# Histogram rows and one-hot destinations cut as bits out of words, keys built first, two evictions per group moved to VectorE

### What is the reference?

```
def gcn_conv(x, W, b, src, dst, n):
    h = x @ W
    s, d = concat(src, arange(n)), concat(dst, arange(n))
    deg = segment_sum(ones, d, n)
    dis = rsqrt(deg)
    return segment_sum(h[s] * (dis[s] * dis[d])[:, None], d, n) + b
g = relu(gcn_conv(service_emb, W1, b1, src, dst, 6250))
g = gcn_conv(g, W2, b2, src, dst, 6250)
y = concat([user_emb[user_idx], g[context_idx].reshape(512, 96)], axis=1) @ fc_W + fc_b
```

### Which lines change?

- A histogram row is no longer one compare-and-multiply per word. Four words per edge hold a one in one of eight places (`bit4`, made by six VectorE instructions per side, twelve in all); eight instructions per batch shift all four words at once and mask two bits of each byte. Rows go from 116 to 128 columns, batches from 142 to 130 edges (12 batches, not 11).
- The destination one-hots of a group are cut the same way out of `bit32`: eight shift-and-mask instructions per half in place of one product. Source one-hots stay.
- A one is now the fp8 number 2, so the scales 0.5 become 0.25 and the evictions multiply by 0.5.
- Pairs 5 and 18 of every group but the first are evicted by VectorE.
- Most constants are built at a late turn of the sort; the keys take six instructions instead of eight (pads not counted), and GpSimd's pads and table come after the first stages.

```diff
-LOW, HIGH, HW, LW = 64, 100, 25, 16
-BCOL = 142
+LOW, HIGH, HW = 64, 100, 25
+ROWS = 128
+BCOL = 130
-UNITS = LW + 13
-ROWS = 4 * UNITS
+UNITS = 8
+VECTOR_PAIRS = (5, 18)
+TWOS = 0x40404040
...
+            for side, (node, at_bit) in enumerate(((dst_i, 0), (src_i, PLO))):
+                V.tensor_scalar(place_c, node, 26 - at_bit, 3 << 26, ALU.logical_shift_left, ALU.bitwise_and)
+                V.tensor_scalar(mid_c, node, 21 - at_bit, 7 << 23, ALU.logical_shift_left, ALU.bitwise_and)
+                link(V.tensor_scalar(half_c, node, 5 + at_bit, 1, ALU.arith_shift_right, ALU.bitwise_and))
+                link(V.scalar_tensor_tensor(out=place_c, in0=place_c, scalar=float(ONE_BITS), in1=mid_c, op0=ALU.add, op1=ALU.add))
+                for half in range(2):
+                    ins = V.scalar_tensor_tensor(out=bit4[:, 2 * side + half, :], in0=half_c, scalar=float(half), in1=place_c.bitcast(F32),
+                                                 op0=ALU.is_equal, op1=ALU.mult)
...
-                    ins = V.scalar_tensor_tensor(out=rows32[n % BUFS][:, u, 0:c1 - c0], in0=code[:, c0:c1], scalar=float(value),
-                                                 in1=one.bitcast(F32)[:, c0:c1], op0=ALU.is_equal, op1=ALU.mult)
+                    ins = V.tensor_scalar(rows32[n % BUFS][:, u, :, 0:c1 - c0], bit4[:, :, c0:c1].bitcast(I32), abs(6 - u), TWOS,
+                                          ALU.logical_shift_left if u <= 6 else ALU.arith_shift_right, ALU.bitwise_and)
...
-                for s in range(2):
-                    ins = V.tensor_tensor(oh32[h][s][:, 0:(b - a) * 32].rearrange("p (n v w) -> p n v w", w=8, v=4),
...
+                V.tensor_tensor(src32[h][:, 0:n * 32].rearrange("p (n v w) -> p n v w", w=8, v=4),
...
+                for i in range(8):
+                    ins = V.tensor_scalar(dst32[h][:, i, :, 0:n], bit32[:, :, a:b].bitcast(I32), abs(6 - i), TWOS,
+                                          ALU.logical_shift_left if i <= 6 else ALU.arith_shift_right, ALU.bitwise_and)
                 ins.then_inc(hot_ready, 1)
+
+            def evict(g, k):
+                gp, n0 = pairs_before(g) + k, k * PAIR
...
+                dve.wait_ge(filled, gp + 1)
+                V.tensor_scalar(adj8[g % SLOTS][:, n0 * P:(n0 + PAIR) * P], pp[gp % 3][:, 0:PAIR * P], 0.5, None, ALU.mult, saturate=False).then_inc(evicted_v, 1)
...
                 if g + 1 < NG:
                     one_hots(g + 1, 0)
+                if g:
+                    evict(g, VECTOR_PAIRS[1])
...
                 if g + 1 < NG:
                     one_hots(g + 1, 1)
+                    evict(g + 1, VECTOR_PAIRS[0])
...
-                    ins = MM(pp[gp % 3][:, (n - n0) * P:(n - n0 + 1) * P], oh8[h][0][:, n - a, :], oh8[h][1][:, n - a, :], start=True, stop=True)
+                    ins = MM(pp[gp % 3][:, (n - n0) * P:(n - n0 + 1) * P], src8[h][:, n - a, :], dst8[h][:, :, n - a, :], start=True, stop=True)
```

More of the change, by code:

```diff
@@ L12 @@
 U16 = mybir.dt.uint16
+U32 = mybir.dt.uint32
 ALU = mybir.AluOpType
@@ L67 @@
 LAG = 3
+VECTOR_PAIRS = (5, 18)
 TURN_X, COPY_X, LINEAR_X = 19, 20, 23
 ONE8 = 0x42600000
+ONE_BITS = 0x3F800000
+TWOS = 0x40404040
 SLOT_BYTES = NH * GC * P
@@ L128, in first_half, with by_vector @@
     return tiles_of(g) // 2 // PAIR * PAIR
+def by_vector(g, k):
+    return g > 0 and k in VECTOR_PAIRS
 def pairs_before(g):
@@ L170, in gcn_kernel @@
         bit_i = sb("bit_i", [P, PLO], I32)
+        guard_i = sb("guard_i", [P, 1], I32)
+        unit_key = sb("unit_key", [P, NH], F32)
         sign = sb("sign", [P, PLO], F32)
@@ L179, in gcn_kernel @@
         same_bf = sb("same_bf", [P, NH], BF16)
-        octal = sb("octal", [P, 2 * NH * GC, 8], I16)
+        octal = sb("octal", [P, NH * GC, 8], I16)
         zero_row = sb("zero_row", [1, BANK], BF16)
@@ L223, in gcn_kernel @@
         adj8 = [at(o, SLOT_BYTES, FP8) for o in adj_at]
-        oh32 = [[at(h * OH_HALF + s * OH_SIDE, OH_SIDE, I32) for s in range(2)] for h in range(2)]
-        oh8 = [[at(h * OH_HALF + s * OH_SIDE, OH_SIDE, FP8).rearrange("p (n c) -> p n c", c=P) for s in range(2)] for h in range(2)]
+        src32 = [at(h * OH_HALF, OH_SIDE, I32) for h in range(2)]
+        src8 = [at(h * OH_HALF, OH_SIDE, FP8).rearrange("p (n c) -> p n c", c=P) for h in range(2)]
+        dst32 = [at(h * OH_HALF + OH_SIDE, OH_SIDE, I32).rearrange("p (k i n) -> p i k n", k=4, i=8) for h in range(2)]
+        dst8 = [at(h * OH_HALF + OH_SIDE, OH_SIDE, FP8).rearrange("p (w n j) -> p w n j", w=32, j=4) for h in range(2)]
         o = ADJ0 + SLOTS * SLOT_BYTES
         NT = NH * GC
[L228 to L231, removed]
+        octets = at(o, 8 * NT * 2, BF16).rearrange("p (n w) -> p n w", w=8)
+        o += 8 * NT * 2
+        quads = at(o, 4 * NT * 2, BF16).rearrange("p (v n) -> p v n", v=4)
+        o += 4 * NT * 2
+        bit32 = at(o, 4 * NT * 4, U32).rearrange("p (v n) -> p v n", v=4)
+        o += 4 * NT * 4
         code = at(o, NT * 4, I32)
         o += NT * 4
[L234 to L243, removed]
+        mid_i, top_i, one_i, place_i, mid_d, top_d = (at(o + k * NT * 4, NT * 4, I32) for k in range(6))
+        o += 6 * NT * 4
+        mid_16 = at(o, 2 * NT * 2, I16).rearrange("p (n k) -> p n k", k=2)
+        o += 2 * NT * 2
         gath = at(o, RING * 2 * P * 4, F32).rearrange("p (k q t) -> p k q t", k=RING, q=NQ2)
@@ L265, in gcn_kernel @@
         assert FREE <= SAME0 + SLOT_BYTES
-        dst_i, src_i, key_i = (at(k * TB, TB, I32) for k in range(3))
-        one_l, lo_q, one_s = dst_i, key_i, at(3 * TB, TB, I32)
+        bit4 = at(0, 4 * TB, U32).rearrange("p (k n) -> p k n", k=4)
         o = 4 * TB
@@ L273, in gcn_kernel @@
         rows_at, cols_at = [o, FREE, FREE + ROWS_B + COLS_B], [o + ROWS_B, FREE + ROWS_B, o + ROWS_B + COLS_B]
-        assert o + ROWS_B + 2 * COLS_B <= KEYS0 and FREE + 2 * ROWS_B + COLS_B <= X0_AT
+        assert o + ROWS_B + 2 * COLS_B + 2 * TB <= KEYS0 and FREE + 2 * ROWS_B + COLS_B <= X0_AT
         X_T = at(rows_at[BUFS - 1], BANK * 4, F32)
-        rows32 = [at(k, ROWS_B, I32).rearrange("p (w n) -> p w n", n=BMAX) for k in rows_at]
+        rows32 = [at(k, ROWS_B, I32).rearrange("p (k i n) -> p i k n", k=4, n=BMAX) for k in rows_at]
         rows8 = [at(k, ROWS_B, FP8).rearrange("p (w n j) -> p w n j", n=BMAX, j=4) for k in rows_at]
@@ L280, in gcn_kernel @@
         high_i = at(cols_at[2], TB, I32)
+        dst_i, src_i = (at(rows_at[0] + k * TB, TB, I32) for k in range(2))
+        place_c, half_c = (at(cols_at[2] + COLS_B + k * TB, TB, I32) for k in range(2))
+        mid_c, one_s = (at(rows_at[1] + k * TB, TB, I32) for k in range(2))
+        assert 2 * TB <= ROWS_B
         assert TB <= HIGH * BMAX
@@ L327, in gcn_kernel @@
         clipped, masked, picked, fields, made1, hot_ready = map(sem, ("clipped", "masked", "picked", "fields", "made1", "hot_ready"))
-        filled, evicted, y_done, y_set, x_set, x_turned, x_copied, z_done, x_done = map(sem, ("filled", "evicted", "y_done", "y_set", "x_set", "x_turned", "x_copied", "z_done", "x_done"))
+        filled, evicted, evicted_v, y_done, y_set, x_set, x_turned, x_copied, z_done, x_done = map(sem, ("filled", "evicted", "evicted_v", "y_done", "y_set", "x_set", "x_turned", "x_copied", "z_done", "x_done"))
         blocks_zero, octal_set, w1_turned, w1_copied, w1_done, w1_set = map(sem, ("blocks_zero", "octal_set", "w1_turned", "w1_copied", "w1_done", "w1_set"))
@@ L385, in gcn_kernel, with wait_evicted @@
             assert n < BUFS or tiles_by[k] >= batch_cols(n - BUFS)[1], (k, n)
+        PAIRS = [(g, k) for g in range(NG) for k in range(pairs_of(g))]
+        def wait_evicted(eng, gp):
+            count = sum(1 for p in PAIRS[:gp + 1] if by_vector(*p) == by_vector(*PAIRS[gp]))
+            eng.wait_ge(evicted_v if by_vector(*PAIRS[gp]) else evicted, count)
         def dis_w(c, w):
@@ L436, in _ @@
             for g in range(NSPILL):
-                sp.wait_ge(evicted, pairs_before(g + 1))
+                for k in range(pairs_of(g) - 1, -1, -1):
+                    if by_vector(g, k):
+                        wait_evicted(sp, pairs_before(g) + k)
+                        break
+                wait_evicted(sp, pairs_before(g + 1) - 1)
                 sp.dma_start(spill[g, :, 0:tiles_of(g) * P], at(adj_at[g % SLOTS], tiles_of(g) * P, U8)).then_inc(spilled[g % SLOTS], 16)
@@ L483, in _ @@
             nc.gpsimd.memset(W2b[:], 0.0).then_inc(blocks_zero, 1)
+            pool.wait_ge(sorted_to, 2)
             for pad in cols_pad:
@@ L486, in _ @@
             ins.then_inc(pads_zero, 1)
-            iota(octal[:], [[0, 2 * NH * GC], [1, 8]], 0, 0).then_inc(octal_set, 1)
+            iota(octal[:], [[0, NH * GC], [1, 8]], 0, 0).then_inc(octal_set, 1)
             pool.wait_ge(clamped, 1)
@@ L604, in _ @@
                     n0, n1 = k * PAIR, min((k + 1) * PAIR, tiles_of(g))
-                    act.wait_ge(filled, gp + 1)
```

(137 more changed lines are left out.)

### What does the profiler show before the change?

The page is one execution under the profiler, slowest core; times in us unless marked ns, Lnnn a source line. Parts: engine busy times, 40 slices in busy tenths (PEclk is TensorE's granted clock), DMA queues, the critical chain, the costliest instruction groups (busy, mean ns, idle before and its releaser), DMA issues.

```text
span 892.2 us, 21426 instructions
## 1 busy us (share of the span) xinstructions
PE 606.0 (68%) x9442; PEld 558.2 (63%) x9442; DVE 724.4 (81%) x1287; ACT 522.5 (59%) x717; POOL 192.1 (22%) x128
## 2 busy tenths in 40 slices
PE   0430663666555664303999888898899899999698
PEld 0330663656455664202898888888898888989443
DVE  9999899999999987986999999999999521111186
ACT  0695778886886711112899999899999920000000
POOL 3000000020000000038666666555620000000310
PEclk9756876886877786556999999999999999999799
DMA  5000000000000000021244444424330089978177
GB/s 111 0 1 0 1 1 0 2 4 1 1 1 1 1 1 1 0 61 44 57 176 168 165 164 167 170 110 152 121 131 3 2 343 387 357 279 298 13 289 290
DMA packets 28223, 90.88 MB, mean 102 GB/s; under 512 B 18493, under 2 KB 20414, under 8 KB 25566
## 3 DMA queue, kind: packets, MB, share of 16 engines
q1 hardware_dynamic: 16126, 74.66, 21.5%
q0 software_dynamic: 3648, 6.69, 3.4%
q10 hardware_dynamic: 8352, 8.11, 2.6%
HBM read 45.29 MB, written 44.16 MB: 100 GB/s over the span
## 4 chain that ended last, share of the span: by engine, by line
DVE 62%; PE 22%; issue 7%; ACT 6%; POOL 1%; DMA 1%; DVEq 0%; SPq 0%; POOLq 0%; ACTq 0%
DVE arena L917 13%; DVE arena L729 13%; DVE arena L730 12%; PE pp L1206 11%; PE pp L1320 5%; DVE arena L719 5%; PE pp L1133 3%; DVE arena L906 3%; ACT arena L606 2%; DVE arena L903 2%; ACT arena L549 2%; DVE arena L872 2%; POOL arena L503 1%; DVE arena L877 1%; DVE arena L894 1%
## 5 line engine op out<-in xcount | busy, mean ns | idle before, releaser
L606 ACT ACTIVATE arena<-pp 128x1024 fp8e4<-128x1024 f32 x307 | 281.4, 1123 | 40.4 <-PE pp L1190 39.8
L503 POOL DMA_INDIRECT arena<-ordered_keys,window x98 | 167.8, 1713 | 291.8 <-DMA ordered_keys<-arena 193.2
L1190 PE MATMUL pp<-arena 128*128 128x128 fp8e4 x2401 | 190.6, 224 | 37.8 <-DVE arena L917 34.6
L549 ACT ACTIVATE arena<-arena,neg_word 128x568 fp8e4<-128x568 bf16 (+1 forms) x275 | 183.7, 769 | 0.0
L1190 PEld LDWEIGHTS pp<-arena 128*128 128x128 fp8e4 x2401 | 145.8, 101 | 49.4 <-issue 22.1
L917 DVE TENSOR_TENSOR arena<-arena 128x3072 int32<-128x3072 bf16 (+3 forms) x52 | 165.7, 3229 | 0.1
L1206 PE MATMUL psY<-arena 128*128 128x96 bf16 x2401 | 153.5, 208 | 2.4 <-ACT y_s L587 1.8
L1133 PE MATMUL pp<-ident,arena 128*128 128x128 f32 x234 | 51.7, 408 | 133.7 <-DVE arena L730 133.7
L729 DVE TENSOR_TENSOR arena<-arena 128x832 f32<-128x832 f32 (+2 forms) x153 | 132.9, 869 | 7.9 <-ACT arena L565 3.9
L730 DVE TENSOR_TENSOR arena<-arena 128x832 f32<-128x832 f32 (+2 forms) x153 | 132.7, 867 | 0.0
L1133 PEld LDWEIGHTS pp<-ident,arena 128*128 128x128 f32 x234 | 45.0, 217 | 136.1 <-DVE arena L730 136.1
(11 more groups left out here) (176 smaller groups left out, 434.0 us busy)
## 6 DMA issues: line engine op xcount, KB each, us to landing
adjacency_spill<-arena SPq DMA_DIRECT2D x9, 3136.0 KB, 10.6
arena<-adjacency_spill SPq DMA_DIRECT2D x9, 3136.0 KB, 11.5
out_dram<-arena SPq DMA_DIRECT2D x12, 512.0 KB, 2.8
out_dram<-arena ACTq DMA_DIRECT2D x8, 512.0 KB, 2.8
arena<-in_L_rec_fc_W_dram SPq DMA_DIRECT2D x1, 3125.0 KB, 11.8
arena<-in_L_rec_fc_b_dram SPq DMA_DIRECT2D x1, 3125.0 KB, 12.5
out_dram<-arena ACTq DMA_DIRECT2D x4, 565.0 KB, 2.9
arena<-ordered_keys,window POOLq DMA_INDIRECT x98, 3.0
```

The lines of the kernel that those rows point to most:

```text
L503: nc.gpsimd.indirect_dma_start(gath[:, k, q, :], None, ordered, bass.IndirectOffsetOnAxis(ap=window[:, q, d:d + 1], axis=0)).then_inc(gat[ ...
L549: ins = nc.scalar.activation(cols8[n % BUFS][:, 4 * u:4 * u + 4, 0:c1 - c0], high4[:, :, c0:c1], ACT.Sign, bias=neg_word[:, u:u + 1], satu ...
L606: nc.scalar.activation(adj8[g % SLOTS][:, n0 * P:n1 * P], pp[gp % 3][:, 0:(n1 - n0) * P], ACT.Copy, saturate=False).then_inc(evicted, 1)
L1190: ins = MM(pp[gp % 3][:, (n - n0) * P:(n - n0 + 1) * P], oh8[h][0][:, n - a, :], oh8[h][1][:, n - a, :], start=True, stop=True)
```

### How long did it take before?

| what | value |
|---|---|
| median of 3 runs | 892.09 us (890.19 to 893.46) |
| profiled execution | 893.98 us, span 892.2 us |
| VectorE busy | 724.4 us (81%) |
| TensorE matmuls, ScalarE, GpSimd busy | 606.0, 522.5, 192.1 us |
| VectorE lines 917 and 719 (one-hots, histogram rows) | 165.7 and 77.5 us |
| ScalarE line 606 (307 evictions of 128x1024) | 281.4 us busy, 1123 ns each |
| chain that ended last | VectorE 62%, TensorE 22% |

### What did the forecast say?

Taking VectorE to bound both changed stages, the prediction summed 29 us gained in the sort, 11 lost and 6 regained at the start, and 10 gained in the groups: 34 us less, 858 us, range 838 to 884.

### Did it help?

The kernel now needs 0.64% more time.

| | before | after |
|---|---|---|
| median (11 runs each) | 892.53 us (890.19 to 895.12) | 898.78 us (894.53 to 900.73) |
| ratio, 95% interval | 1 | 1.0064 (1.0047 to 1.0080) |
| profiled execution, span | 893.98, 892.2 us | 902.05, 900.2 us |
| VectorE busy | 724.4 us | 688.4 us |
| ScalarE busy | 522.5 us | 508.9 us |

The account below looks back on a forecast made before the run.

Parts of the forecast that it names:

- no long wait for the two pairs, since TensorE runs a few pairs ahead of VectorE: Groups: moving two evictions of 1,024 PSUM words to VectorE was expected to cause no long wait; ScalarE gets room.
- The groups' work: Groups, VectorE: net saving about 0.9 us a group after paying for two evictions, 10 us in twelve groups.
- The split of the keys into codes: Groups, VectorE: the fields were to take about 0.9 us less a group.
- The two evictions: Groups: estimated from 692 ns for 512 words at 1.2 us each, putting 2.4 us back on VectorE.
- A half's destination one-hots: Groups: product of about 3.4 us replaced by eight shifts of 400 words, estimated 2.2 us; 2.4 us less a group.
- The sort: Histogram rows: 319 instructions, 77.5 us, become an estimated 33 us; 44 us saved, of which 29 us was counted.
- the two terms of the estimate: Histogram: about 0.55 ns a word and some 60 ns, giving an estimated 345 ns for each 520-word instruction.
- the slower way that was named: Strided shifts run near 1.1 ns a word; rows' 19 us lost at turns, about 915 us; chance of slower 0.09.
- A turn: Sort: filling during key transposes falls from 1.81 to about 0.8 us; some 1 us opens at each of about 15.
- The start: Before the sort: codes 11 us longer, 6 us given back by shorter keys and moved constants.
- The histogram's codes: Start: six shifts and six two-input instructions at about 1.0 and 1.9 us, against seven shifts: 11 us longer.
- shorter keys and moved constants: Start: shorter keys and constants moved into a late turn were to give 6 us back.

### Why was the prediction wrong?

**The main cause.** The change made the kernel slower, 898.8 us against 892.5 (ratio 1.0064), because VectorE evicts pair 18 of each group too late (a pair is one of three PSUM buffers of eight adjacency tiles). With all evictions back on ScalarE the changed kernel took 866.1 us (0.9693 of before), 3.7% or 33 us less than with two on VectorE. With pair 18 alone put back it took 865.7 us, so pair 5 by itself cost nothing. The bits out of words and the rest of the change gain 28 us; the eviction of pair 18 takes all of it and 6 us more, some 26 of the 33 us by coming too late.

**The step that failed: "no long wait for the two pairs, since TensorE runs a few pairs ahead of VectorE".** That TensorE is ahead is the trouble. It fills pair 18 and comes back for that buffer three pairs later, while VectorE is still expanding the next group's one-hots: TensorE stands up to 3.4 us, 2.9 in most groups. The prediction followed the wait for filled pairs and overlooked a second arrow back: behind pair 23 TensorE runs the linear step of the group before, and VectorE needs its result before it can go on. So TensorE's stop came back to VectorE, as waits of up to 3.5 us and 34.6 us in all, and the group grew from 24.7 to 26.7 us. Two runs with as many evictions on VectorE show that the waiting and not only the work was the cost: with the linear step put ahead of the held pair 879.5 us (0.9842), with pair 21, which is filled shortly before VectorE comes to it, in place of 18 874.1 us (0.9769). The second gives back about 26 of the 33 us. What remains down to 866.1 us fits the work: with two evictions of 1.21 us VectorE is full again (23.88 of 24.42 us in a group), while with all on ScalarE a group takes 23.05 us and ScalarE is full.

**The slower clock behind the stop, a part of the loop that the forecast did not have.** In nine of the ten groups measured, TensorE's granted clock fell from 1.00 (2.4 GHz) to 0.50 (1.2 GHz) for some 3.4 us behind the stop, so the linear step came later still, and VectorE waited 2.3 to 2.8 us for it. In the one group where the clock stayed at 1.00, VectorE waited 1.18 us and the group took 25.53 us. If that group is typical, about 1.2 of the 2.0 us by which a group grew went by way of the clock. No run kept the clock up with everything else the same, so this share is an estimate from one group.

**The groups' work: right in kind, too large a gain.** VectorE was to save 0.9 us a group net of the two evictions, 10 us in twelve groups. The split of the keys into codes fell from about 6.5 to 5.45 us a group, about as forecast. The two evictions took 1.21 us each, as estimated. A half's destination one-hots went from 3.4 us to 2.5 or 2.6, not to 2.2: eight instructions of 384 words follow each other at 0.32 us. So VectorE's work fell by about 0.4 us a group, net of the evictions, and not by 0.9. In the run with pair 21 a group is 24.2 us against 24.7: an estimated 5 us in the kernel where 10 were forecast.

**The sort: 29 us forecast, 20 measured.** A strided cut of 520 words takes 0.34 us from start to start, as estimated, although the two terms of the estimate (0.55 ns a word and 60 ns) give 975 ns for the row of 1,664 words and not its 1,020. So the slower way that was named, shifts at half that rate and 915 us, fell; by its own terms (5 us at the start, 0.8 + 2.4 - 0.9 us in each of twelve groups) it would have come to about 925. A turn came out as forecast, with no gain: one that lasted 4.03 us before, from 203.54 to 207.57 us, is this in the kernel after (timeline of VectorE):

```profile
195.38 0.68 DVE L756 TENSOR_TENSOR arena<-arena 128x512 f32<-128x512 f32 x1
...
197.39 0.76 DVE L746 TENSOR_SCALAR arena<-arena 128x520 int32<-128x520 int32 x2
199.42 0.69 DVE L754 SCALAR_TENSOR_TENSOR arena<-arena 128x512 f32<-128x512 f32 x1 [1.26 <-ACT arena L588]
```

That is 4.04 us: transposing and copying back set the length, the filling fell from 1.81 to 0.76 us, and the wait grew from 0.21 to 1.26. What was over-sized is the gain between turns. The sum charged 243 ns for an old histogram row, but two of them lengthened a stage by 0.44 us, and they covered a gap. A stage with two old rows took 2.31 us; now it takes 2.22 us with one new row and 1.98 us with none, of which 0.11 us is the wait for the stage before. With a row in about six of ten stages that is 0.19 us a stage; over the 105 stages that carry the histogram, an estimated 20 us, which is about what the sort lost.

**The start: 5 us longer forecast, 6.4 measured.** The histogram's codes take 18 us in place of 7, as forecast, and the keys are shorter by 2. Of the constants that moved into a late turn only 2.8 us came back, since VectorE now waits 6.0 us for the edges; shorter keys and moved constants were to give 6 us together and gave 4.8.

**The price of an eviction.** Evicting 1,024 words out of PSUM took VectorE 1,212 ns, while an instruction over 1,024 words within SBUF took 705 ns (line 906). The Trainium skill, "VectorE: DVE Perf Modes", Why PSUM operands drop a tier, says that an fp32 operand in PSUM holds VectorE to its single rate; the trace agrees.

### What carries over to other kernels?

Before a share of a queue's work moves to another in-order engine, write down for each moved piece when the producer wants the buffer back and where the new engine stands at that moment; then follow every arrow from the held producer back to the new engine, not only the one that the piece itself has. An engine that was 98% busy and is now 90% busy, with no other engine full, is a sign to look for a loop; the cure is to choose a piece that becomes ready just before the engine comes by (pair 21), or to move the dependent step ahead of the hold. Work that fills a wait on other engines is worth nothing when it shrinks.

### What did the runs show of the hardware?

TensorE's clock fell after nine of ten of its stops at pair 21 in the kernel after, and not after the tenth. In the group from 534.25 us the granted clock was 1.00 before and during the stop of 2.89 us that ended at 541.3 us; from 542.6 to 544.7 us it was 0.50, the lower level of 1.2 GHz, and at 546.2 us it was back at 1.00. Behind the stop that ended at 568.0 us, as long, it stayed at 1.00 (2.4 GHz). The group with the drop took 26.70 us, the one without 25.53, and VectorE's wait for the linear step was 2.52 us in the first and 1.18 in the second:

```profile
570.91 0.29 DVE L984 CAST arena<-psX 128x128 bf16<-128x128 f32 x1 [1.18 <-PE psX L1268]
```

So the drop seems to have added about 1.2 us to a loop that was slower than before even without it. In the kernel before, three of ten groups had such a drop and were no longer than the others, since VectorE, busy nearly all the time, set their length:

```profile
564.82:589.46 24.64, 22.07 (x391) 21.13 (x391) 24.16 (x34) 22.31 (x27) 13.59 (x8) 0.93 0.39 151
589.46:614.23 24.77, 22.76 (x426) 21.36 (x423) 24.29 (x34) 24.30 (x30) 15.69 (x9) 1.00 0.42 156
```

At the start of the kernel before, two of VectorE's first scalar operations, of 128 words, took 3.0 and 3.5 us and ended within 0.1 us of GpSimd's fills and table (2.67 us from 1.66, 4.05 us from 4.30); with those moved behind the first stages, the same operations took 0.28 and 0.23 us. The timeline before:

```profile
1.45 2.96 DVE L651 TENSOR_SCALAR diff<-iota_lo,chan 128x128 f32<-128x128 f32 x1
...
1.66 2.67 POOL L485 MEMSET arena<- 128x1001 int32 x3
...
4.30 4.05 POOL L476 IOTA octal<- 128x3136 int16 x1
...
4.88 3.55 DVE L654 TENSOR_SCALAR ident<-diff 128x128 f32<-128x128 f32 x1
```

Behind the first stages of the sort, in the kernel after, the moved fills overlap two histogram rows:

```profile
37.66 0.42 DVE L746 TENSOR_SCALAR arena<-arena 128x520 int32<-128x520 int32 x1
37.80 1.09 POOL L510 MEMSET arena<- 128x931 int32 x1 [36.09 <-DVE arena L757]
38.84 1.69 POOL L510 MEMSET arena<- 128x931 int32 x2
39.87 0.94 DVE L746 TENSOR_SCALAR arena<-arena 128x520 int32<-128x520 int32 x1
```

The fill that began during a row took 1.09 us, the next two 0.87 each; the row that began during a fill took 0.94 us, where others took 0.42. The Trainium skill, "SBUF — State Buffer", Who interferes with whom, says that a GpSimd operation and a VectorE operation that uses both of its ports shut each other out for a whole instruction, whichever comes second waiting. The rows behind the first stages agree, in both directions, and so does VectorE's operation at 4.88 us, which began during the table and ended with it. The operation at 1.45 us goes further: it is recorded 0.21 us ahead of the three fills, and it lasted through all of them and not through one.
